# Where ScalarE copies the next image's v in its step of the third layer

## The chip, the cores and the metric

The kernel runs on one core of one Trainium2 chip. The metric is the time of one execution on the device in microseconds (us), the median of three executions.

## What the kernel computes

Four layers in a row on 16 images of 128 channels and 256 places: two convolution-like attention layers, then two layers that treat the 256 places of an image as tokens, each with an attention and a routed feed-forward part. The change touches the attention of the third layer alone. Cut to that, the reference is:

```
def _L2_attn_ref(x, gn_scale, gn_bias, w_qkv, b_qkv, w_proj, b_proj):   # 8 heads of 16
    h = group_norm(x) * gn_scale + gn_bias
    qkv = (h @ w_qkv + b_qkv).reshape(B, N, H, 3, d)
    q, k, v = (qkv[..., 0, :], qkv[..., 1, :], qkv[..., 2, :])
    scores = jnp.einsum('bnhd,bmhd->bhnm', q, k) * (1.0 / np.sqrt(d))
    attn = jax.nn.softmax(scores, axis=-1)
    vals = jnp.einsum('bhnm,bmhd->bnhd', attn, v).reshape(B, N, C)
    return vals @ w_proj + b_proj + x
```

After it each token is layer-normed and multiplied with a router's weights; these logits are made in the same stage.

## The kernel before

The kernel is written by hand: each engine has its own program, and semaphores order them. The third layer's attention is one stage between two barriers. It goes over 16 images in 4 **steps** each, 64 steps in all. In a step one pair of (128 queries, 4 heads) is scored. The order inside a step is the order of the code in each engine's `l2_step`, which gets the step of now (`cur`) and those before it: `at[2]` is the pair scored two steps ago, `at[8]` and `at[11]` the rows of eight and eleven steps ago. Each engine first runs 16 steps written out, then a loop over eight steps (two images) at a time that goes round five times, then the last steps written out. `s` is the step in the group of eight, so the fourth step of an image is `s % 4 == 3`.

What each engine does in a fourth step, in its order:

- TensorE (PE): the scores of this step (L1900); the next image's v into PSUM bank 7 (`l2_v`, L1862); the second half of probabilities times v of the image before (`l2_pv`, L1875) and two transposes of the reciprocal sums of the heads (L1880), whose end counts up `l2["pv"]`; eight transposes of the probabilities of two steps ago (L1927); the output projection of a tile of rows (L1940), which writes bank 7 too and so waits until the next image's v was copied out of it (`l2["vs"]`). The step after it begins with its own scores (L1900), then the transpose of a normed tile of rows (L1839), eight transposes (L1927) and the router's matmul (L1849).
- ScalarE (ACT): `rT2`, the copy of the heads' transposed sums (L914), which waits for `l2["pv"]`; the first half of the transposed probabilities (L924); the copy of the next image's v into `vp2` (`l2_v`, L905), which waits for the v matmul and, since `vp2` has two buffers, for `l2["pv"]` of the image that used this buffer; then four exponentials with their sums (L935). The step after it begins with the copy of the transposed rows, `raT` (L891), for which the router's matmul waits.
- VectorE (DVE): the maximum over the scores (L1322), a reciprocal (L1329), the second half of the transposed probabilities (L1336), the sum of a row tile with its residual (`row_total`, L1251), its norm (`row_norm`, L1276) and the next-but-one image's input (L1232).

The wait of the projection, in the code of TensorE:

```
if cur is not None and more:
    pe.wait_ge(l2["k"] if s % 4 == 1 else l2["vs"], b + 2)
pe.matmul(ps[:, bank, 0:C], oT2[:, r2 * P:r2 * P + P], mat("p2"), start=True, stop=True).then_inc(l2["proj"], 1)
```

Of the kernel before, what the change touches and what calls it, by code (L numbers as in the profile page):

```python
# [15 lines left out]
B, C, HW = 16, 128, 256  # L16
# [86 lines left out]
def first(i, n):  # L103

    return isinstance(i, int) and i < n
# [32 lines left out]
def build(nc, a, out):  # L138
    ctx = ExitStack()
    with ctx:  # L140
        def sb(name, shape, dt=F32):
            return ctx.enter_context(nc.sbuf_tensor(name, shape, dt))
# [163 lines left out]
        more = sb("more", [1, 1], U32)  # L306
# [86 lines left out]
        def by_key(pc, pair):  # L393

            q, h = pc // 2 % 2 * P, 4 * (pc % 2) + 2 * pair
            return pT2[:, pc // 4, :, h:h + 2, q:q + P].rearrange("p t h q -> p h t q")
# [6 lines left out]
        def row_tile(c):  # L403

            if c is None or c[1] % 2 == 0:
                return None
            return 4 * c[0] + c[1] // 2, c[1] // 2 % 2
# [7 lines left out]
        def row_banks(at, tile):  # L415

            if at[0] is None and at[3] is None:
                u = tile[1]
                return 4 + u, u, 2 + u
            return 7, 7, 7  # L420
# [329 lines left out]
        def _(act):  # L750
# [134 lines left out]
            def row_aT(call, at):  # L885
                tile = row_tile(at[11])
                if tile is not None:
                    r, u = tile
                    act.wait_ge(rn["aT"], NT * call + r + 1)
                    act.wait_ge(rn["lg"], NT * call + r)  # L890
                    act.activation(raT[:, :], ps[:, row_banks(at, tile)[1], P:2 * P], ACT.Copy).then_inc(rn["aTs"], 1)  # L891


            def l2_qk(b, u):
                act.wait_ge(l2["qk"], b + 1)
                if not isinstance(b, int) or b >= 2:
                    act.wait_ge(l2["sc"], 4 * b - 4)
                act.activation(q2[:, u, :], ps[:, 7, 0:HW], ACT.Identity, bias=vec("bq2")).then_inc(l2["q"], 1)
                act.activation(k2[:, u, :], ps[:, 7, HW:512], ACT.Identity, bias=vec("bk2")).then_inc(l2["k"], 1)

            def l2_v(b, u):
                act.wait_ge(l2["v"], b + 1)
                if not isinstance(b, int) or b >= 2:
                    act.wait_ge(l2["pv"], b - 1)
                act.activation(vp2[:, u, :, :, :].rearrange("p t a (h x) -> p (t a h) x", x=48)[:, :, 0:D2],  # L905
                               ps[:, 7, 0:HW].rearrange("p (x d) -> p x d", d=D2), ACT.Copy).then_inc(l2["vs"], 1)

            def l2_step(*at):
                cur, prev2 = at[0], at[2]
                row_aT(0, at)  # L910
                if at[4] is not None and at[4][1] % 4 == 3:
                    act.wait_ge(l2["pv"], 2 * at[4][0] + at[4][1] // 4 + 1)
                    act.wait_ge(l2["oTs"], 2 * at[4][0] + at[4][1] // 4)
                    act.activation(rT2[:, :], ps[:, 6, HW:512], ACT.Copy).then_inc(l2["rTs"], 1)  # L914
                more = cur is not None and (not isinstance(cur[0], int) or 2 * cur[0] + cur[1] // 4 + 1 < B)
                if more and cur[1] % 4 == 1:
                    l2_qk(2 * cur[0] + cur[1] // 4 + 1, 1 - cur[1] // 4)
                if prev2 is not None:
                    pk, pc = prev2
                    i, b = 8 * pk + pc, 2 * pk + pc // 4  # L920
                    act.wait_ge(l2["pT"], 8 * i + 4)
                    if pc % 4 == 0 and not first(b, 2):
                        act.wait_ge(l2["pv"], b - 1)
                    act.activation(by_key(pc, 0), ps[:, 4, :].rearrange("p (h t q) -> p h t q", h=2, t=2),  # L924
                                   ACT.Copy).then_inc(l2["pTs"], 1)
                if more and cur[1] % 4 == 3:
                    l2_v(2 * cur[0] + cur[1] // 4 + 1, 1 - cur[1] // 4)
                if cur is not None:
                    k, s = cur
                    m, u, b = 8 * k + s, s % 2, 2 * k + s // 4  # L930
                    act.wait_ge(l2["mx"], m + 1)
                    if prev2 is not None:
                        act.wait_ge(l2["pT"], 8 * (m - 1))
                    for h in range(4):
                        act.activation(p2[:, u, h, :], ps[:, 2 * u + h // 2, (h % 2) * HW:(h % 2 + 1) * HW], ACT.Exp,  # L935
                                       bias=mx2[:, u, h:h + 1], accum_out=sm2[:, u, h:h + 1]).then_inc(l2["exp"], 1)

            l2_qk(0, 0)
            act.wait_ge(setup_pool, 2)
            l2_v(0, 0)  # L940
            by_chunks(act, 11, l2_step)
            stage_end(act, 3)

# [1275 lines left out]
```

## Time and profile before

| what | value |
|---|---|
| time before, median of 3 runs | 1129.77 us (1129.5 to 1130.79) |
| the profiled execution, its own time | 1122.3 us |
| its span, first to last instruction | 1120.5 us |
| TensorE busy | 838.9 us (75%) |
| VectorE busy | 742.0 us (66%) |
| ScalarE busy | 620.1 us (55%) |
| GpSimd busy | 550.5 us (49%) |

The busy shares are means over all stages, so none of them says what bounds the stage that the change touches. That stage runs from about 293 to 540 us of the span, and its steady part, with every kind of work in it, from about 323 to 507 us. The profile names an engine's idle time by what ended it, in brackets behind an instruction: "[0.62 <-ACT arena L905]" is 0.62 us idle, ended by ScalarE's instruction of line 905. "issue" is idle time in which nothing that the profile shows was waited for. PEld are TensorE's weight loads. Fp32 matmuls have two records each.

### The profile page before, as it was taken

The page shows a single profiled execution, that of the slowest core. Times are in us where ns is not written, and L with a number is a line of the kernel's source. Part 1 is how long each engine was busy: PE and PEld are TensorE (multiplying, and loading weights), DVE is VectorE, ACT ScalarE, POOL GpSimd, SP SyncE. Part 2 cuts the span into 40 slices and gives each one's busy share as a digit, 9 for nine tenths or more (in the row PEclk, how much of TensorE's full clock was granted, in tenths as well). Part 3 has the DMA queues.
Part 4 walks back from the last instruction along what each step waited for, and adds up shares of the span by engine and source line. Part 5 has one row for each costly group of instructions (what it writes and reads, how often), then busy time and mean ns, then how long its engine had stood idle before and what let it go on. Part 6 is the DMA issues. An engine that isn't in the chain of part 4 may idle for free. (4 is left out here: it accounts for less than half of the span.)

```text
span 1120.5 us, 22738 instructions
## 1 busy us (share of the span) xinstructions
PE 838.9 (75%) x7256; PEld 644.4 (58%) x7256; DVE 742.0 (66%) x1717; ACT 620.1 (55%) x1934; POOL 550.5 (49%) x594
## 2 busy tenths in 40 slices
PE   4777775996699999997102766189999999999316
PEld 2555554775466666665101545078878888887213
DVE  6999993676477777776782000256977887786675
ACT  4899994775487777785100222156656665655000
POOL 5788882465322222222003788466666766765101
PEclk9999998999699999999555887589999999999558
DMA  8700000000000000000501333700000000000202
GB/s 267 187 6 0 0 2 1 1 0 1 1 2 1 1 0 0 0 1 2 150 3 41 57 56 43 163 2 2 2 1 0 0 0 0 1 2 1 75 1 80
DMA packets 44275, 32.24 MB, mean 29 GB/s; under 512 B 2902, under 2 KB 41078, under 8 KB 44214
## 3 DMA queue, kind: packets, MB, share of 16 engines
q1 hardware_dynamic: 38311, 27.00, 8.4%
q0 software_dynamic: 5808, 4.46, 3.0%
q8 instruction: 32, 0.52, 0.2%
q14 instruction: 28, 0.23, 0.1%
q10 hardware_dynamic: 96, 0.03, 0.0%
HBM read 18.56 MB, written 12.86 MB: 28 GB/s over the span
## 5 line engine op out<-in xcount | busy, mean ns | idle before, releaser
L1021 ACT ACTIVATE arena<-ps,arena 128x256 f32<-128x256 f32 x256 | 117.8, 472 | 36.3 <-DVE arena L1550 23.4
L2074 PEld LDWEIGHTS ps<-arena 128*128 128x128 f32 x1024 | 121.8, 192 | 15.6 <-issue 12.4
L2074 PE MATMUL ps<-arena 128*128 128x128 f32 x1024 | 127.9, 278 | 1.4 <-POOL arena L704 1.4
L2052 PE MATMUL ps<-arena,wdn 128*128 128x256 f32 x512 | 123.0, 384 | 2.2 <-POOL wdn L681 2.2
L935 ACT ACTIVATE arena<-ps,arena 128x256 f32<-128x256 f32 x256 | 118.3, 486 | 4.0 <-DVE arena L1322 3.5
L704 POOL TENSOR_TENSOR arena<-wpost,arena 128x512 f32<-128x512 f32 x64 | 66.5, 1039 | 93.0 <-DVE arena L1555 93.0
L2052 PEld LDWEIGHTS ps<-arena,wdn 128*128 128x128 f32 x512 | 94.7, 192 | 13.8 <-POOL wdn L681 2.7
L1550 DVE TENSOR_REDUCE arena<-ps 128x4 f32<-128x1024 f32 x64 | 77.9, 1218 | 31.0 <-PE ps L2052 30.8
L1322 DVE TENSOR_REDUCE arena<-ps 128x4 f32<-128x1024 f32 x64 | 78.1, 1222 | 15.7 <-PE ps L1900 15.4
L537 POOL TENSOR_TENSOR arena<-arena 128x1024 f32<-128x1024 f32 x32 | 61.1, 1909 | 35.1 <-DVE arena L1104 35.0
L1900 PE MATMUL ps<-arena 32*128 32x256 f32 x512 | 72.3, 408 | 3.2 <-ACT arena L935 2.3
L1012 ACT ACTIVATE wdn<-ps 128x512 f32<-128x512 f32 x64 | 38.1, 596 | 65.9 <-PE ps L2074 65.9
L597 POOL TENSOR_TENSOR big<-ra,const 128x128 f32 (+1 forms) x64 | 32.2, 502 | 82.6 <-DVE ra L1276 82.6
L681 POOL TENSOR_TENSOR wdn<-arena,wpre 128x512 f32<-128x512 f32 x64 | 67.9, 1062 | 1.3
L1927 PE MATMUL ps<-const,arena 128*128 128x128 f32 x512 | 67.5, 275 | 0.2 <-ACT arena L924 0.2
L1336 DVE COPY arena<-ps 128x512 f32<-128x512 f32 x64 | 43.7, 683 | 35.6 <-PE ps L1927 35.6
L1565 DVE COPY wdn<-ps 128x512 f32<-128x512 f32 x64 | 43.6, 682 | 34.9 <-PE ps L2074 34.9
L1462 DVE TENSOR_TENSOR arena<-ps,gat 128x512 f32<-128x512 f32 x8 | 5.5, 692 | 88.7 <-PE ps L1992 65.7
L1927 PEld LDWEIGHTS ps<-const,arena 128*128 128x128 f32 x512 | 57.4, 141 | 9.2 <-issue 5.9
L543 POOL TENSOR_TENSOR arena<-arena 128x1024 f32<-128x1024 f32 x32 | 61.2, 1913 | 1.2 <-DVE arena L1115 1.2
L590 POOL TENSOR_TENSOR rrs<-rve,work 128x1 f32<-128x1 f32 x64 | 34.9, 545 | 47.8 <-DVE rve L1265 47.8
L658 POOL DMA_INDIRECT sums_d<-arena,idx x32 | 50.6, 1582 | 14.2 <-issue 8.5
(322 smaller groups left out, 2170.2 us busy)
## 6 DMA issues: line engine op xcount, KB each, us to landing
rows_d<-big SPq DMA_DIRECT2D x2, 2048.0 KB, 8.7
big<-sums_d SPq DMA_DIRECT2D x4, 768.0 KB, 8.9
big<-in_x SPq DMA_DIRECT2D x4, 512.0 KB, 8.4
sums_d<-wdn SPq DMA_DIRECT2D x1, 2048.0 KB, 10.6
sums_d<-tt SPq DMA_DIRECT2D x1, 2048.0 KB, 15.5
out<-wdn SPq DMA_DIRECT2D x8, 256.0 KB, 2.1
arena<-in_wup SPq DMA_DIRECT2D x8, 170.5 KB, 2.5
wdn<-in_wdn SPq DMA_DIRECT2D x1, 1360.0 KB
```

Of the source, the lines that this page charges most:

```text
L537: pool.tensor_tensor(x, x, mx0[:, u, :].unsqueeze(2).broadcast_to([P, 16, 64]), ALU.subtract).then_inc(l0["shift"], 1)
L543: pool.tensor_tensor(x, x, sm0[:, s1 % 2, 1, :].unsqueeze(2).broadcast_to([P, 16, 64]), ALU.mult).then_inc(l0["norm"], 1)
L681: pool.tensor_tensor(qx3[:, u, t, :, :], x.unsqueeze(2).broadcast_to([P, 4, H2, QB]), wpre[:, :].unsqueeze(1).unsqueeze(3).broadcast_to([P ...
L704: pool.tensor_tensor(mix3[:, u, :, :], wpost[:, :].unsqueeze(1).broadcast_to([P, 4, P]), rc3[:, u, :].unsqueeze(2).broadcast_to([P, 4, P]) ...
L935: act.activation(p2[:, u, h, :], ps[:, 2 * u + h // 2, (h % 2) * HW:(h % 2 + 1) * HW], ACT.Exp, bias=mx2[:, u, h:h + 1], accum_out=sm2[:, ...
L1021: act.activation(p3[:, u, h, :], ps[:, 2 * u + h // 2, (h % 2) * HW:(h % 2 + 1) * HW], ACT.Exp, bias=mx3[:, u, h:h + 1], accum_out=sm3[:, ...
L1322: dve.tensor_reduce(mx2[:, u, :], ps[:, 2 * u:2 * u + 2, :].rearrange("p a (h k) -> p (a h) k", k=HW), AX.X, ALU.max, negate=True).then_in ...
L1550: dve.tensor_reduce(mx3[:, u, :], ps[:, 2 * u:2 * u + 2, :].rearrange("p a (h k) -> p (a h) k", k=HW), AX.X, ALU.max, negate=True).then_in ...
L1900: ins = pe.matmul(ps[:, 2 * u + g, v * HW:(v + 1) * HW], qm2[rows, bu, v, qt * P:qt * P + P], k2[rows, bu, :], start=True, stop=True)
L1927: pe.transpose(ps[:, 4 + h // 2, ((h % 2) * 2 + kt) * P:((h % 2) * 2 + kt + 1) * P], p2[:, pc % 2, h, kt * P:kt * P + P], ident).then_inc( ...
L2052: ins = pe.matmul(ps[:, 2 * u + t // 2, (t % 2) * HW:(t % 2 + 1) * HW], qx3[:, bu, 4 * c4 + t, :, :].rearrange("p h q -> p (h q)"), qk3[:, ...
L2074: pe.matmul(ps[:, 4 + kt, t * P:(t + 1) * P], p3[:, pc % 2, t, kt * P:kt * P + P], mix3[:, pc % 2, t, :], start=True, stop=True).then_inc( ...
```

## The change

On ScalarE, in each step, the copy of the next image's v moves from behind the copy of the transposed probabilities to the first place behind `row_aT`, so ahead of the copies of the heads' sums and of the transposed probabilities. Nothing is added or left out, and no wait is changed.

```
             def l2_step(*at):
                 cur, prev2 = at[0], at[2]
                 row_aT(0, at)
+                more = cur is not None and (not isinstance(cur[0], int) or 2 * cur[0] + cur[1] // 4 + 1 < B)
+                if more and cur[1] % 4 == 3:
+                    l2_v(2 * cur[0] + cur[1] // 4 + 1, 1 - cur[1] // 4)
                 if at[4] is not None and at[4][1] % 4 == 3:
                     act.wait_ge(l2["pv"], 2 * at[4][0] + at[4][1] // 4 + 1)
                     act.wait_ge(l2["oTs"], 2 * at[4][0] + at[4][1] // 4)
                     act.activation(rT2[:, :], ps[:, 6, HW:512], ACT.Copy).then_inc(l2["rTs"], 1)
-                more = cur is not None and (not isinstance(cur[0], int) or 2 * cur[0] + cur[1] // 4 + 1 < B)
                 if more and cur[1] % 4 == 1:
                     l2_qk(2 * cur[0] + cur[1] // 4 + 1, 1 - cur[1] // 4)
                 if prev2 is not None:
...
                     act.activation(by_key(pc, 0), ps[:, 4, :].rearrange("p (h t q) -> p h t q", h=2, t=2),
                                    ACT.Copy).then_inc(l2["pTs"], 1)
-                if more and cur[1] % 4 == 3:
-                    l2_v(2 * cur[0] + cur[1] // 4 + 1, 1 - cur[1] // 4)
                 if cur is not None:
```

ScalarE before, in the fourth step of an image (the last of the second group of eight): the end of the step before, the three copies, the exponentials. L914 is the copy of the heads' sums, L924 that of the transposed probabilities, L905 that of v.

```order
L935 ACTIVATE arena<-ps,arena 128x256 x3
L914 ACTIVATE arena<-ps 128x256 [waits l2_oTs,l2_pv]
L924 ACTIVATE arena<-ps 128x2x2x128 [waits l2_pT]
L905 ACTIVATE arena<-ps 128x16x16 [waits l2_pv,l2_v]
L935 ACTIVATE arena<-ps,arena 128x256 [waits l2_pT,l2_mx]
```

The same place now; L914 has become L917 and L924 has become L926, and the other lines keep their numbers.

```order
L935 ACTIVATE arena<-ps,arena 128x256 x3
L905 ACTIVATE arena<-ps 128x16x16 [waits l2_pv,l2_v]
L917 ACTIVATE arena<-ps 128x256 [waits l2_oTs,l2_pv]
L926 ACTIVATE arena<-ps 128x2x2x128 [waits l2_pT]
L935 ACTIVATE arena<-ps,arena 128x256 [waits l2_pT,l2_mx]
```

The copy of v stands two places further ahead, and it waits for the same count of `l2_pv` as the copy that stood first. No instruction of another engine has moved. TensorE at the same place, before and now, from the second half of probabilities times v to the first matmul of the next step:

```order
L1875 MATMUL ps<-arena 32x256 x8
L1878 ISA
L1880 MATMUL ps<-const,arena 128x128 [waits l2_rx]
L1880 MATMUL ps<-const,arena 128x128
L1922 REGISTER_ALU
L1927 MATMUL ps<-const,arena 128x128 [waits l2_pTs,l2_exp]
L1927 MATMUL ps<-const,arena 128x128 x3
L1927 MATMUL ps<-const,arena 128x128 [waits l2_pTd]
L1927 MATMUL ps<-const,arena 128x128 x3
L1940 MATMUL ps<-mats,arena 128x128 [waits l2_vs,rn_lgs,l2_oTs]
L1896 ISA [waits l2_qm,l2_k]
L1900 MATMUL ps<-arena 128x256 [waits l2_exp]
```

Nothing moved here: eight transposes still stand between the matmul that raises `l2_pv` (L1880) and the projection that waits for `l2_vs` (L1940).

## Rows read from the trace of the kernel before

**Rows 1.** Busy time in the stage's steady part; columns in the order PE, PEld, DVE, ACT, POOL.

```profile
core 0: us, PE busy (x) PEld busy (x) DVE busy (x) ACT busy (x) POOL busy (x), PEclk, DMA share, GB/s
323.00:507.00 184.00, 171.96 (x1461) 123.23 (x1458) 133.89 (x321) 144.58 (x524) 47.44 (x86) 1.00 0.00 1
```

**Rows 2.** All waits of PE in this stretch: total us, times, longest us.

```profile
PE ps L1940 <- ACT arena L905: 8.0, 13, 0.6
PE ps L1940 <- ACT arena L899: 2.4, 10, 0.2
PE ps L1900 <- issue: 1.0, 4, 0.2
```

**Rows 3.** Timeline of a fourth step and the next: start us, us, engine, line.

```profile
415.08 0.71 PE L1862 MATMUL ps<-mats,arena 128*128 128x128 f32 x4
...
417.00 1.04 PE L1927 MATMUL ps<-const,arena 128*128 128x128 f32 x8
417.28 0.39 ACT L914 ACTIVATE arena<-ps 128x256 f32<-128x256 f32 x1 [1.24 <-PE ps L1880]
417.63 0.60 ACT L924 ACTIVATE arena<-ps 128x512 f32<-128x512 f32 x1
418.07 0.69 DVE L1336 COPY arena<-ps 128x512 f32<-128x512 f32 x1 [1.23 <-PE ps L1927]
418.13 0.38 ACT L905 ACTIVATE arena<-ps 128x256 f32<-128x256 f32 x1
418.39 0.48 ACT L935 ACTIVATE arena<-ps,arena 128x256 f32<-128x256 f32 x1
418.62 0.30 PEld L1940 LDWEIGHTS ps<-mats,arena 128*128 128x128 f32 x2 [0.82 <-issue]
418.65 0.46 PE L1940 MATMUL ps<-mats,arena 128*128 128x128 f32 x2 [0.62 <-ACT arena L905]
...
419.04 1.13 PE L1900 MATMUL ps<-arena 32*128 32x256 f32 x8
...
419.28 0.29 DVE L1251 TENSOR_TENSOR tt<-ps,big 128x128 f32 x1 [0.52 <-PE ps L1940]
...
419.49 0.34 DVE L1276 TENSOR_SCALAR ra<-tt,rmv,rrs 128x128 f32 x1
...
420.10 0.23 ACT L935 ACTIVATION_READ_ACCUMULATOR arena<-ps,arena 128x1 f32 x1
...
420.10 0.33 PE L1839 MATMUL ps<-const,ra 128*128 128x128 f32 x1
...
420.47 0.28 ACT L891 ACTIVATE raT<-ps 128x128 f32<-128x128 f32 x1
...
421.04 0.30 PEld L1849 LDWEIGHTS ps<-wr,raT 128*128 128x128 f32 x2
```

**Rows 4.** Timeline, an image earlier, whose next step opens a new round of the loop.

```profile
402.24 0.38 ACT L914 ACTIVATE arena<-ps 128x256 f32<-128x256 f32 x1 [1.23 <-PE ps L1880]
...
404.39 1.13 PE L1900 MATMUL ps<-arena 32*128 32x256 f32 x8 [0.24 <-issue]
...
405.45 0.33 PE L1839 MATMUL ps<-const,ra 128*128 128x128 f32 x1
...
405.90 0.28 ACT L891 ACTIVATE raT<-ps 128x128 f32<-128x128 f32 x1 [0.53 <-PE ps L1839]
...
406.38 0.30 PEld L1849 LDWEIGHTS ps<-wr,raT 128*128 128x128 f32 x2
```

**Rows 5.** Timeline of PE in the last image, where L1940 waits for no copy.

```profile
510.66 1.09 PE L1927 MATMUL ps<-const,arena 128*128 128x128 f32 x8
...
511.59 0.49 PE L1940 MATMUL ps<-mats,arena 128*128 128x128 f32 x2
...
512.00 0.73 PEld L1900 LDWEIGHTS ps<-arena 32*128 32x128 f32 x8
512.01 1.13 PE L1900 MATMUL ps<-arena 32*128 32x256 f32 x8
```

**Rows 6.** Timeline: the last sum of four exponentials and L891 behind it.

```profile
397.11 0.24 ACT L935 ACTIVATION_READ_ACCUMULATOR arena<-ps,arena 128x1 f32 x1
397.20 0.31 ACT L891 ACTIVATE raT<-ps 128x128 f32<-128x128 f32 x1
```

More of the change, by code:

```diff
@@ L910, in l2_step @@
                 row_aT(0, at)
+                more = cur is not None and (not isinstance(cur[0], int) or 2 * cur[0] + cur[1] // 4 + 1 < B)
+                if more and cur[1] % 4 == 3:
+                    l2_v(2 * cur[0] + cur[1] // 4 + 1, 1 - cur[1] // 4)
                 if at[4] is not None and at[4][1] % 4 == 3:
@@ L914, in l2_step @@
                     act.activation(rT2[:, :], ps[:, 6, HW:512], ACT.Copy).then_inc(l2["rTs"], 1)
-                more = cur is not None and (not isinstance(cur[0], int) or 2 * cur[0] + cur[1] // 4 + 1 < B)
                 if more and cur[1] % 4 == 1:
@@ L925, in l2_step @@
                                    ACT.Copy).then_inc(l2["pTs"], 1)
-                if more and cur[1] % 4 == 3:
-                    l2_v(2 * cur[0] + cur[1] // 4 + 1, 1 - cur[1] // 4)
                 if cur is not None:
```

## The prediction

> **What bounds the kernel now.** I read the windows view first, for the stage that the change touches. In its steady part TensorE is busy 171.96 of 184 us (93%), ScalarE 144.58 (79%) and VectorE 133.89 (73%), and TensorE's granted clock is 1.00, the 2.4 GHz level [rows 1]. So TensorE, which runs its matmuls in program order, sets the pace, and what counts is each stretch in which it stands idle. The view of waits, for PE alone, lists all of these: 13 waits of the projection L1940 for ScalarE's copy of v (8.0 us, so 0.62 each), 10 waits of the other L1940 of an image for the copy of k (2.4 us), and 4 short stops at the turn of the loop (1.0 us) [rows 2]. The first is the largest, and it is the one that the change aims at. The images are those from the third to the fifteenth: in the first two no rows have reached L1940, and in the last there is no next v.
>
> The timeline then shows how one such wait comes about [rows 3]. At 417.28 ScalarE, idle for 1.24 us, is released by L1880. It copies the heads' sums (0.39), then half of the transposed probabilities (0.60), and only from 418.13 the next image's v (0.38, end 418.51). TensorE began its eight transposes at 417.00, had them done at 418.04, and stands until 418.65.
>
> **What the change does to the copy.** It keeps its two waits. The v matmul was over at 415.79 [rows 3], so that wait is met. But the buffer that the copy writes was read by the probabilities-times-v matmuls of this very step, so the copy also waits for `l2_pv`, which L1880 raises: it cannot fill the 1.24 us in which ScalarE idles. It starts when L914 started, at 417.28, 0.85 earlier than before, and ends at 417.66. A copy's end reached TensorE 0.14 later (418.51 to 418.65) [rows 3], so L1940 may start from 417.80.
>
> **The gain of one image, before other limits.** When could L1940 start without a wait? In the last image it follows its transposes with no wait: 0.93 from the start of L1927 to L1940, and 1.35 to the scores L1900 behind it [rows 5]. In the image shown it is 2.04 to L1900 (417.00 to 419.04) [rows 3]. The copy is ready at 417.80 and 0.93 after 417.00 is 417.93, so the copy is in time by 0.13, and L1900 comes **0.69** earlier (2.04 less 1.35). I take starts, not the idle of 0.62 in brackets, since in rows 5 a matmul starts 0.16 before the end shown for the one ahead of it.
>
> The Trainium skill, in Perfetto Trace Analysis under Tensor Engine Instruction (MATMUL, LD_WEIGHTS), says that the end of a TensorE record is computed and not observed. The overlap of 0.16 in the row just named agrees with it. Whoever went by those ends would give an image 0.62 at most and the thirteen 8.1 us; by the starts it is 9.0.
>
> **What is late next.** Two chains beside TensorE must come forward as well, and neither comes all the way.
>
> VectorE's sum of a row tile, L1251, waited 0.52 for L1940; before that it is held by L1336, which follows the transposes and doesn't move [rows 3]. So L1251 and the norm L1276 come 0.52 earlier, and with them the transpose L1839, which started 0.27 after L1276 ended (419.83 to 420.10).
>
> ScalarE's three copies take what they took: L914 to L924 is 0.35, L924 to the next 0.50, L905 to the next 0.26, in all 1.11 from 417.28 to the exponentials at 418.39, in either order [rows 3]. So the exponentials stay where they are, and the last sum stands at 420.10. L891 can follow it by 0.09, as it does where its data is there [rows 6]: 420.19, which is 0.28 earlier than 420.47. It then ends at 420.47, and the router's weight load L1849 can begin some 0.11 later (as L1940's load did behind the copy of v, 418.51 to 418.62), at 420.58 instead of 421.04: **0.46** earlier. This is the smallest, so it is what such an image gains; TensorE waits there some 0.2 anew, and the rest of the 0.69 is lost.
>
> Where the next step opens a round of the loop, TensorE loses 0.24 to the turn, and L891 waited 0.53 [rows 4]. It can come 0.53 earlier, at 405.37, end at 405.65, and the load of L1849 begin at 405.76, not 406.38: **0.62**. The stops at the turn tell how many such images there are, 4 [rows 2], which leaves 9.
>
> **What else moves, and costs nothing.** The heads' sums are copied 0.26 later; the multiplication on VectorE that reads them stands two steps further on, behind all that is named here. The half of the transposed probabilities starts 0.26 later, at 417.89, ends at 418.49 and can be seen at 418.63; the next transposes, which overwrite their bank, follow L1839, so not before 419.6. Should both covers be gone, the cost would be 0.26 an image. No DMA and no queue of SP or POOL has been passed. In the first two images ScalarE's sum of work is the same and nothing waits for the copy: 0.
>
> **The sum.** 9 x 0.46 + 4 x 0.62 = 4.14 + 2.48 = 6.6 us. The profiled execution took 1122.3 (span 1120.5, 1.8 around it), so it would be 1115.7. It is 7.5 under the median of the timed runs, 1129.77; I take the same difference from the median: **1123.1 us**. The stages behind only start sooner.
>
> **The rivals.**
>
> *Nothing takes its place.* If L891 or the router's weights are not held, because the exponentials come forward or the weight load is taken later than I think, each of the 13 gives 0.69: 9.0 us, 1120.8. For it: the limits rest on hundredths, and the four images at the turn have nearly the room. Against it: ScalarE's copies have no less work. Chance 0.20.
>
> *ScalarE becomes the bound.* TensorE then gains only what L891 itself can come forward: 0.28 in nine images, 0.53 in four, 4.6 us in all, 1125.1. For it: ScalarE is busy 79% of the stretch now [rows 1], and after the change its fourth step and the one after it have no idle left between the copy of v and L891. Against it: it has idle time again a step later. Also here belongs a copy of v that starts 0.2 late behind its two waits: it would eat the 0.13 of room. Chance 0.18.
>
> *The change doesn't do what it says.* The copy is put first but held by `l2_pv`. If that release came at the end of the transposes and not before them, L1940 would wait as before: 0, 1129.8. Against it: L914, with the same wait, started at 417.28, 0.76 ahead of that end [rows 3]. Chance 0.09.
>
> *Slower, by the displaced probabilities.* The copy of the transposed probabilities lies on the way of the next transposes. It decides once it is seen later than these could start; there is about 1.0 us of room (418.63 against 419.6). If the room were gone, each of 13 images would wait 0.26 more and, with L1940's wait given back by nothing, the time would be 3.4 us longer: 1133.2. Chance 0.05. The Trainium skill, in PSUM — Partial Sum Buffer under Engine vs sequencer instructions, says that ScalarE's queue is a strict FIFO, so that a copy that waits at its head holds all that stands behind it. The rows agree, L924 starting only behind L914; here the head waits for the same event as before.
>
> **How the numbers follow.** My forecast has 0.48, and with the rivals' 0.20, 0.18, 0.09 and 0.05 that is 1. A measurement can tell about 0.2% (2.3 us) from no change. Faster by more than that: the forecast and the first two rivals, 0.86; within it the third, 0.09; slower the fourth, 0.05. The range takes in 1120.8 and 1125.1 with the spread of the runs around them (0.3 below the median, 1.0 above): 1120.0 to 1126.2. It leaves out the last two cases, 0.14.
>
> **What would show it.** In the profile of the changed kernel PE's wait for L905 should be gone from the waits, the one for L899 stay at 0.2 each. In a fourth step L905 should stand right behind L1880, L1940 about 0.9 behind the first transpose, and the exponentials as far behind L1880 as before (1.1). A small new wait, 0.1 to 0.3, should stand at L1849 for L891 or at L1839 for L1276, and not in the four images at the turn. From one fourth step to the next, over a turn of the loop, it was 15.04 us (L1880's release of ScalarE at 402.24 and at 417.28 [rows 3, 4]); it should be 14.4. I am wrong if L1940 still waits, if L1927 waits for L926, or if the stage's gain is eaten behind its end.

## The result: 1.1% faster, and by more than the range allowed

The changed kernel took 1115.18 us (median of 4 runs, 1114.12 to 1120.72), the kernel before 1129.63 in the same measurement (4 runs, 1127.59 to 1130.79): a ratio of 0.9893, with an interval of 0.9871 to 0.9916. Forecast were 1123.1 us, and 1120.0 to 1126.2. The direction was right and the time lies below the range. Two later measurements of the same kernel, told with the experiments, give 1118.44 and 1119.42, which is also below it.

The profiled execution of the changed kernel took 1115.12 us, with a span of 1113.3: 7.2 less than the 1122.3 of the kernel before. That is close to the 6.6 of the prediction's sum, and it is a coincidence. The windows view shows why. Its four stretches are the stage from its first score matmul L1900 to its last, the 509 us behind it, the scores of the layer after that, and the rest to the end. First the kernel before:

```profile
core 0: us, PE busy (x) PEld busy (x) DVE busy (x) ACT busy (x) POOL busy (x), PEclk, DMA share, GB/s
293.40:517.04 223.64, 208.43 (x1744) 149.32 (x1744) 161.34 (x372) 177.73 (x646) 54.42 (x98) 0.99 0.00 1
517.04:1026.03 508.99, 372.21 (x2575) 306.12 (x2572) 298.88 (x721) 214.63 (x714) 291.72 (x307) 0.86 0.14 29
1026.03:1040.70 14.67, 10.48 (x108) 8.26 (x106) 8.58 (x32) 4.29 (x15) 5.05 (x8) 1.00 0.00 1
1040.70:1120.50 79.80, 30.77 (x153) 18.59 (x151) 53.55 (x149) 5.16 (x9) 7.64 (x10) 0.64 0.17 55
```

Then the same four stretches of the changed kernel:

```profile
293.99:507.87 213.88, 206.91 (x1745) 149.42 (x1744) 159.51 (x372) 172.81 (x646) 54.17 (x98) 0.99 0.00 1
507.87:1016.85 508.98, 372.48 (x2575) 306.74 (x2572) 299.24 (x721) 214.62 (x714) 291.75 (x307) 0.86 0.13 29
1016.85:1031.52 14.67, 10.48 (x108) 8.26 (x106) 8.57 (x32) 4.30 (x15) 5.05 (x8) 1.00 0.01 1
1031.52:1113.30 81.78, 33.00 (x153) 20.11 (x151) 53.51 (x149) 5.17 (x9) 7.63 (x10) 0.60 0.17 54
```

The stage is 9.76 us shorter (223.64 to 213.88), not 6.6. The next two stretches last the same to 0.01. The last one is 1.98 longer, and its granted clock is 0.60 where it was 0.64: the same instructions, a matmul phase at a lower clock. The stage also began 0.59 later. 9.76 less 1.98 and 0.59 is the 7.2.

The waits of PE in the stage show the step that the change aims at. They answer to [rows 2]:

```profile
engine line waited for: us in total, times, longest us
PE ps L1940 <- ACT arena L899: 2.4, 10, 0.2
PE ps L1900 <- issue: 0.9, 4, 0.2
PE ps L1839 <- issue: 0.2, 1, 0.2
```

The 13 waits for L905 (8.0 us) are gone, and the 10 for L899 stand as they were. PE itself shows no new wait worth a name. Among TensorE's weight loads there is a new one, some 28 us apart, so once in each round of two images (the views list waits from 0.15 us on):

```profile
PEld ps L1849 <- ACT raT L891: 0.8, 5, 0.2
```

The timeline of a fourth step and the one behind it, at the place that answers to [rows 3], shows the rest:

```profile
412.61 0.44 PE L1880 MATMUL ps<-const,arena 128*128 128x128 f32 x2
...
412.89 1.04 PE L1927 MATMUL ps<-const,arena 128*128 128x128 f32 x8
413.15 0.39 ACT L905 ACTIVATE arena<-ps 128x256 f32<-128x256 f32 x1 [1.21 <-PE ps L1880]
413.43 0.38 ACT L917 ACTIVATE arena<-ps 128x256 f32<-128x256 f32 x1
413.65 0.30 PEld L1940 LDWEIGHTS ps<-mats,arena 128*128 128x128 f32 x2
413.69 0.60 ACT L926 ACTIVATE arena<-ps 128x512 f32<-128x512 f32 x1
413.76 0.39 PE L1940 MATMUL ps<-mats,arena 128*128 128x128 f32 x2
...
414.08 1.13 PE L1900 MATMUL ps<-arena 32*128 32x256 f32 x8
414.17 0.49 ACT L935 ACTIVATE arena<-ps,arena 128x256 f32<-128x256 f32 x1
...
414.57 0.28 DVE L1251 TENSOR_TENSOR tt<-ps,big 128x128 f32 x1
414.76 0.34 DVE L1276 TENSOR_SCALAR ra<-tt,rmv,rrs 128x128 f32 x1
...
415.16 0.33 PE L1839 MATMUL ps<-const,ra 128*128 128x128 f32 x1
...
415.87 0.24 ACT L935 ACTIVATION_READ_ACCUMULATOR arena<-ps,arena 128x1 f32 x1
415.97 0.32 ACT L891 ACTIVATE raT<-ps 128x128 f32<-128x128 f32 x1
...
416.33 0.30 PEld L1849 LDWEIGHTS ps<-wr,raT 128*128 128x128 f32 x2 [0.16 <-ACT raT L891]
```

L905 stands right behind L1880's release, and L917 and L926 (the old L914 and L924) follow. L1940 starts 0.87 behind the first transpose and the scores 1.19; before, it was 1.65 and 2.04 [rows 3]. L891 starts 3.08 behind that transpose (3.47 before), and the load of L1849 3.44 (4.04 before).

### The profile page after: what moved, and what is told of

It reads as the page before. It is cut to its first block and busy times, and to the rows that moved or that the text cites. A ratio compares the mean times of both kernels' runs of the same rounds, so it can differ in the third digit from the quotient of the medians.

```text
span 1113.3 us, 22738 instructions
## 1 busy us (share of the span) xinstructions
PE 840.4 (75%) x7256; PEld 647.1 (58%) x7256; DVE 740.7 (67%) x1717; ACT 614.9 (55%) x1934; POOL 550.3 (49%) x594
## 5 line engine op out<-in xcount | busy, mean ns | idle before, releaser
L1900 PE MATMUL ps<-arena 32*128 32x256 f32 x512 | 72.3, 408 | 3.0 <-ACT arena L935 2.1
L1927 PE MATMUL ps<-const,arena 128*128 128x128 f32 x512 | 67.7, 275 | 0.2 <-ACT arena L926 0.2
L1927 PEld LDWEIGHTS ps<-const,arena 128*128 128x128 f32 x512 | 57.0, 141 | 9.4 <-issue 5.9
L935 ACT ACTIVATION_READ_ACCUMULATOR arena<-ps,arena 128x1 f32 x256 | 57.8, 226 | 0.0
```

The costliest lines, as they stand in the source:

```text
L1900: ins = pe.matmul(ps[:, 2 * u + g, v * HW:(v + 1) * HW], qm2[rows, bu, v, qt * P:qt * P + P], k2[rows, bu, :], start=True, stop=True)
L1927: pe.transpose(ps[:, 4 + h // 2, ((h % 2) * 2 + kt) * P:((h % 2) * 2 + kt + 1) * P], p2[:, pc % 2, h, kt * P:kt * P + P], ident).then_inc( ...
```

## The experiments

Three questions were open. First, how much the change is worth: the first measurement says 12.1 us by its ratio (1.07% of 1129.63), the stage's trace 9.8, the pair of profiles 7.2. Second, whether what the stage saves reaches the end of the kernel one for one, or whether the stages behind it give part back or add to it. Third, what bounds a fourth step now. Each expectation names the theories that it sets against each other.

**The kernel before, again (b1_before).** No edit.

> The kernel before, once more, for more runs of it and a second trace. Theory 1 (the change takes some 7 us out of its stage, and the rest of the measured difference of 12 to 14 us is TensorE's clock in other stages, which differs from run to run): the runs fall into two groups some 6 to 7 us apart, near 1122 and near 1129, the longer ones at a lower mean granted clock (0.88 against 0.89); the stage from 323 to 507 us has the same length in this trace as in the first one, to 0.3 us, whatever the run's total. Theory 2 (the change is worth 12 to 14 us and the first profiled execution of the kernel before was short in the very stage): the stage's steady part is some 5 to 7 us longer in this trace than in the first.

Measured: 1128.61 us (12 runs, 1126.72 to 1131.38) against 1129.15 for the kernel before in the runs shared by this comparison (17 runs, 1124.55 to 1132.22); ratio 1.0004, interval 0.9990 to 1.0017. So a difference of zero is measured as zero. But single runs of one kernel lie 7.7 us apart. The trace shows where. The windows view of this execution, for the stage and for the last part:

```profile
294.62:518.23 223.61, 208.42 (x1745) 149.34 (x1744) 161.25 (x372) 177.44 (x646) 54.41 (x98) 0.99 0.00 1
1044.00:1124.90 80.90, 32.44 (x152) 19.87 (x151) 53.51 (x149) 5.16 (x9) 7.64 (x10) 0.60 0.17 54
```

The stage takes 223.61, as in the first trace (223.64). The last part takes 80.90 and not 79.80, at a granted clock of 0.60 and not 0.64, with no edit at all. That part's difference between the two profiles of the result thus says little about the change. Of theory 1 the unchanged length of the stage came true, and longer runs do have the lower clock (0.881 to 0.884 in the four above 1130, 0.885 to 0.889 in the others); but its two groups did not show: no run of the twelve is near 1122. Theory 2, a longer stage in this trace, falls.

**The changed kernel, again (b1_after, b2_after).** No edit; two measurements, each beside its own runs of the kernel before.

> The changed kernel once more. Theory 1: runs near 1115 and some near 1121 to 1122, the longer ones at a lower clock, and the stage is 7.2 us shorter than that of before in both traces. Theory 2: all runs near 1115 or below and no second group; the difference of the medians stays at 12 to 14 us.

> The changed kernel a third time, to narrow the interval. Theory 1 (the stage saves 9.7 us, as counted in the traces from L1880 to L1880, and all else is run-to-run clock): the stage is again 180.8 us from the first L1880 to the fourteenth, against 189.7 before, and the difference of the medians over all runs comes near 10 us. Theory 3 (the shorter stage also shifts the later stages to a better place against TensorE's clock): the difference stays at 11 us or more.

Measured: 1118.44 (6 runs, 1115.81 to 1120.57), ratio 0.9905 [0.9885, 0.9924]; and 1119.42 (6 runs, 1116.97 to 1121.53), ratio 0.9920 [0.9895, 0.9945], the kernel before at 1128.9 (17 runs). All 16 runs of the changed kernel together lie between 1114.12 and 1121.53, their middle at 1118.3, which is 10.6 less than 1128.9. From the first L1880 of the stage to its fourteenth it takes 180.78 us here and 180.81 in the second, 180.78 in the first trace, against 189.73 in the kernel before; this stretch holds twelve of the thirteen images that gain. So the saving in the stage repeats to 0.03 us. It is more than the 7.2 that theory 1 of the first of these expectations took from the pair of profiles, and the six runs there lie spread from 1115.81 to 1120.57, not in two groups; nor did the 12 to 14 of its theory 2 stay. In the third measurement the medians differ by 9.5 (1128.9 less 1119.42), which is with theory 1 there and below the 11 that theory 3 asked for, though its interval reaches that far (0.9895 is 11.9 us). The 14.5 between the medians of the first measurement does not repeat: three of its four runs were among the quickest of the sixteen. In one of the traces part of the spread falls into the stage's own beginning, where the granted clock is lower:

```profile
294.55:510.94 216.39, 209.57 (x1744) 151.72 (x1744) 159.57 (x372) 173.24 (x646) 54.30 (x98) 0.98 0.00 1
```

216.39 and not 213.88 for the same work, at 0.98 and not 0.99, while first to fourteenth L1880 inside it take their 180.78. Up to the first L1880 it is 24.24 us at a clock of 0.79, in the first trace 21.71 at 0.90, which is the whole difference.

**v in second place (b1_v_second).** The copy of v behind the heads' sums and ahead of the transposed probabilities:

```diff
-                if more and cur[1] % 4 == 3:
-                    l2_v(2 * cur[0] + cur[1] // 4 + 1, 1 - cur[1] // 4)
                 if at[4] is not None and at[4][1] % 4 == 3:
...
                     act.activation(rT2[:, :], ps[:, 6, HW:512], ACT.Copy).then_inc(l2["rTs"], 1)
+                if more and cur[1] % 4 == 3:
+                    l2_v(2 * cur[0] + cur[1] // 4 + 1, 1 - cur[1] // 4)
```

> The copy of v in the second place: behind the copy of the heads' sums, still ahead of the transposed probabilities. By my working it starts some 0.3 us later than in the first place and is seen by TensorE 0.1 to 0.2 us after the projection could start, so the projection waits for it again by 0.1 to 0.3 in 13 images; but in nine of these the router's matmul, which waits for ScalarE's copy of the rows, has that room anyway: the stage is 0 to 2 us longer than that of the changed kernel. If instead being first is what counts (nothing of the gain without it), it is 4 us or more longer.

Measured: 1119.19 us (6 runs, 1115.44 to 1122.23), ratio 0.9908 [0.9884, 0.9933], which no measurement here tells from the changed kernel's. The trace does. Its timeline of a fourth step:

```profile
416.31 1.04 PE L1927 MATMUL ps<-const,arena 128*128 128x128 f32 x8
416.59 0.39 ACT L915 ACTIVATE arena<-ps 128x256 f32<-128x256 f32 x1 [1.23 <-PE ps L1880]
416.87 0.38 ACT L905 ACTIVATE arena<-ps 128x256 f32<-128x256 f32 x1
417.14 0.60 ACT L926 ACTIVATE arena<-ps 128x512 f32<-128x512 f32 x1
417.36 0.30 PEld L1940 LDWEIGHTS ps<-mats,arena 128*128 128x128 f32 x2 [0.26 <-issue]
...
417.39 0.46 PE L1940 MATMUL ps<-mats,arena 128*128 128x128 f32 x2
```

The copy of v ends at 417.25, L1940 starts 0.14 later, and that is 1.08 behind the first transpose: the copy decides again, 0.21 later than in the changed kernel (0.87). First to fourteenth L1880 take 182.04, so 1.26 more than changed and 7.7 less than before. That lies in the 0 to 2 us that were expected. Most of the gain comes from passing the long copy of the probabilities; the heads' sums are worth the rest. It also confirms the prediction's 0.14 between a copy's end and L1940 [rows 3].

**The heads' sums a step later (b1_rt_late, b2_rt_late).** If ScalarE's first copies hold L891 and L1849, one copy less in the fourth step should let them come sooner. From the changed kernel, the copy of the heads' sums is taken a step later, behind the copy of the transposed probabilities:

```diff
-                if at[4] is not None and at[4][1] % 4 == 3:
-                    act.wait_ge(l2["pv"], 2 * at[4][0] + at[4][1] // 4 + 1)
...
                                    ACT.Copy).then_inc(l2["pTs"], 1)
+                if at[5] is not None and at[5][1] % 4 == 3:
+                    act.wait_ge(l2["pv"], 2 * at[5][0] + at[5][1] // 4 + 1)
+                    act.wait_ge(l2["oTs"], 2 * at[5][0] + at[5][1] // 4)
+                    act.activation(rT2[:, :], ps[:, 6, HW:512], ACT.Copy).then_inc(l2["rTs"], 1)
```

> The changed kernel, with the copy of the heads' sums taken out of the fourth step and put into the next step behind the transposed probabilities. It tests the limit on ScalarE that I gave: if the copy of the rows is held by ScalarE's work in the fourth step, the exponentials there and that copy come 0.26 us earlier, the wait of the router's weight load for it is gone, and the stage is 1 to 2 us shorter than the changed kernel's. If VectorE's norm holds the chain alone, or the next step's exponentials come later for it, it is 0 to 1 us longer.

> The changed kernel with the heads' sums copied one step later, again: its stage was 0.47 us shorter than the changed kernel's in the trace. Expected 0.5 us faster than the changed kernel in the stage's trace, which the medians can't tell.

Measured: 1117.63 us (6 runs), ratio 0.9903 [0.9882, 0.9925], and 1117.02 (6 runs), 0.9903 [0.9879, 0.9926]: no difference from the changed kernel that these runs can tell. In the trace first to fourteenth L1880 take 180.31 and 180.23, so 0.47 and 0.58 less than changed; 1 to 2 were expected of it, so this expectation was too large. The timeline of the first of them, a fourth step and the next:

```profile
414.02 1.04 PE L1927 MATMUL ps<-const,arena 128*128 128x128 f32 x8
414.28 0.39 ACT L905 ACTIVATE arena<-ps 128x256 f32<-128x256 f32 x1 [1.22 <-PE ps L1880]
414.65 0.60 ACT L922 ACTIVATE arena<-ps 128x512 f32<-128x512 f32 x1
...
416.95 0.30 ACT L891 ACTIVATE raT<-ps 128x128 f32<-128x128 f32 x1
...
417.30 0.30 PEld L1849 LDWEIGHTS ps<-wr,raT 128*128 128x128 f32 x2
```

L891 starts 2.67 behind L905 (2.82 in the changed kernel), and the load of L1849 no longer waits for it. ScalarE did hold this place, but by about 0.1 an image in one image of each round. It is not what bounds the changed kernel: TensorE is, busy for 206.91 of the stage's 213.88 us.

**Nine copies more at the stage's end (b2_padded).** The changed kernel with nine copies on VectorE behind the stage's last step. They read the dead probabilities and write dead buffers, so nothing is computed from them:

```diff
             by_chunks(dve, 11, l2_step)
+            flat = p2.rearrange("p u h k -> p (u h k)")
+            for i in range(9):
+                dve.tensor_copy(
...
             stage_end(dve, 3)
```

> The changed kernel, with nine copies of dead tiles on VectorE at the end of the stage, which every engine waits for: some 5 to 9 us of plain idle time, read from the trace. It leaves the stage's gain and moves the later stages back to about where they stood before. Theory 1: slower than the changed kernel by just what the copies take in the trace, to 1.5 us. Theory 3: slower by more than that, by 3 us or more.

Measured: 1123.96 us (12 runs, 1120.9 to 1128.26), ratio 0.9965 [0.9947, 0.9983]; that is 4.5 more than the changed kernel's 1119.42 in the same comparison by the medians, 5.1 by the two ratios. The timeline groups the nine copies in one row, and shows what stands behind them:

```profile
533.42 0.19 DVE L1285 TENSOR_TENSOR lg<-ps,rb 128x32 f32<-128x32 f32 x1 [1.57 <-PE ps L1854]
533.53 5.23 DVE L1355 COPY arena<-arena 128x1024 f32<-128x1024 f32 x9
538.89 1.22 DVE L1373 TENSOR_REDUCE arena<-lg 128x32 f32<-128x1024 f32 x1
```

In the changed kernel the same two stand next to each other:

```profile
528.96 0.19 DVE L1285 TENSOR_TENSOR lg<-ps,rb 128x32 f32<-128x32 f32 x1 [1.57 <-PE ps L1849]
529.30 1.22 DVE L1368 TENSOR_REDUCE arena<-lg 128x32 f32<-128x1024 f32 x1
```

From L1285 to the reduction it is 5.47 us with the copies and 0.34 without, so 5.1 us were put in at the end of the stage. They come out at the end of the kernel as 4.5 to 5.1, which is one for one as closely as these runs can tell; the scatter of the 12 and the 6 runs leaves some 2 us of room either way (an estimate from their times). From the reduction to the end of the span the two traces take 583.51 and 584.00. So the 3 us or more on top that theory 3 asked for are not there; a smaller effect is not excluded.

**v behind the exponentials (b2_v_last).** From the kernel before, the other way: the copy of v last in its step, 1.82 later than it stood (four exponentials):

```diff
-                if more and cur[1] % 4 == 3:
-                    l2_v(2 * cur[0] + cur[1] // 4 + 1, 1 - cur[1] // 4)
...
                                        bias=mx2[:, u, h:h + 1], accum_out=sm2[:, u, h:h + 1]).then_inc(l2["exp"], 1)
+                if more and cur[1] % 4 == 3:
+                    l2_v(2 * cur[0] + cur[1] // 4 + 1, 1 - cur[1] // 4)
```

> The suspected cost made larger: the kernel before, with the copy of v put last in the step, behind the four exponentials. The copy then ends at 420.33 in the terms of the step shown in the rows, not at 418.51, so if the projection's wait for it is what sets the pace, TensorE waits 1.8 us more in each of 13 images: the stage is 21 to 25 us longer than before (about 1151). If the wait were covered by something else ending as late, it would be less than 10 us longer.

Measured: 1192.4 us (6 runs, 1190.1 to 1194.52), ratio 1.0568 [1.0541, 1.0595]: 63.5 longer, not 21 to 25. The waits of PE:

```profile
PE ps L1940 <- ACT arena L905: 31.7, 13, 2.4
```

This is what was expected: 31.7 less the 8.0 of before is 23.7, and 13 x 1.82 is 23.7. The copy comes as much later as what was put ahead of it on ScalarE takes. (The Trainium skill, in PSUM — Partial Sum Buffer under Engine vs sequencer instructions, calls ScalarE's queue a strict FIFO; this trace agrees to 0.1 us.) What was not expected is behind the wait. The windows view, for three stretches around the first of the long waits, which the timeline further down shows, and for one behind the third (at 379.67):

```profile
326.00:337.00 11.00, 9.04 (x84) 6.14 (x82) 6.49 (x13) 8.88 (x35) 1.99 (x3) 1.00 0.00 1
337.00:347.00 10.00, 9.19 (x36) 6.81 (x37) 5.20 (x13) 3.67 (x14) 1.51 (x3) 0.55 0.01 2
347.00:357.00 10.00, 9.15 (x82) 6.53 (x81) 5.57 (x13) 7.16 (x26) 2.43 (x4) 0.94 0.00 0
380.00:390.00 10.00, 9.73 (x81) 7.17 (x81) 7.94 (x19) 6.91 (x24) 3.35 (x6) 1.00 0.01 2
```

and the timeline, with a score matmul of the same shape ahead of the wait and behind it:

```profile
331.35 1.13 PE L1900 MATMUL ps<-arena 32*128 32x256 f32 x8
...
337.81 0.56 PE L1940 MATMUL ps<-mats,arena 128*128 128x128 f32 x2 [2.44 <-ACT arena L905]
...
338.30 2.07 PE L1900 MATMUL ps<-arena 32*128 32x256 f32 x8
```

Behind the first of these waits, in which TensorE idles 2.44 us, the granted clock is 0.55 in the next 10 us: mostly the lower level of 1.2 GHz, eight scores taking 2.07 and not 1.13, and 36 matmul records standing where 82 to 84 stand on either side. But not every wait is followed by it: behind the third the clock stays at 1.00. First to fourteenth L1880 take 241.76, which is 52.0 more than before. Of the twelve images in this stretch five lose 1.81 to 1.84 us, so the longer wait and no more, and seven lose 6.0 to 6.6. The twelve longer waits are 21.8 us, so some 30 us, more than half, go with the lower clock. All of the 63.5 lies in this stage: first to sixteenth L1880 take 64.1 us more. Why five images kept the clock stays open.

## Why the prediction was wrong, point by point

**What held.** TensorE set the pace; the wait for L905 is gone in all thirteen images; the copy could not start before L1880's release, and did start with it (0.54 behind L1880's start); the ten waits for L899 stayed; in the stage's steady part nothing waits for the displaced probabilities or heads' sums; a small wait at L1849 for L891 appeared, and not in the images at the turn. Over a turn, from one copy released by L1880 to the next, 15.04 us became 14.10 (399.05 to 413.15), where 14.4 was named. The rivals with a wait left in place, or slower, had nothing in the trace.

**What failed: the sizes.** The prediction's sum was 6.6 us for thirteen images. Measured from one L1880 to the next, eight images gained 0.59 to 0.71 (5.27 together), one 0.80 and four 0.86 to 0.88 (3.48): 9.55, with 0.2 more at the stage's two ends. The step that failed is "What is late next": its limit for the nine images between the turns was sized too low, at 0.46, where they gained 0.59 to 0.80, and its limit for the four at the turn, 0.62, was not there, where they gained 0.86 to 0.88. The term ahead of it was small too.

- *The gain of an image before other limits, 0.69.* It took the spacing without a wait, 1.35, from the last image [rows 5], where L1940 starts 0.93 behind the transposes and the scores 0.42 behind L1940. That row is of the image's second step, not of a fourth. In a fourth step it is 0.87 also in the kernel before, in the last image (518.62 to 519.49). In the changed kernel it is 0.87 and 0.32, so 1.19. The raw gain is 0.85 (2.04 less 1.19).
- *VectorE: L1839 0.52 earlier.* The lag of 0.27 between L1276's end and L1839 [rows 3] was read as the time of a release. It was not: in the changed kernel L1839 starts 0.06 behind that end (415.10 to 415.16). Before, TensorE was still at its scores, of which L1839 stands 1.06 to 1.08 behind the start in both kernels. So L1839 came 0.83 earlier. L1276 came 0.62 earlier, not 0.52, and in the image shown VectorE held L1839 by 0.02 at most.
- *ScalarE: L891 0.28 earlier, L1849 0.46.* The three copies were said to take 1.11 in either order. They take 1.02 (413.15 to 414.17), since the long copy costs 0.48 and each short one 0.26 to 0.28 to the next start. The 0.35 from L914 to L924 was more than the copy: the long copy stood 0.63 behind the first of the transposes that it copies, as it does again in b1_rt_late with one copy less ahead of it (414.02 to 414.65), so it was waiting for them; in the changed kernel it comes at 0.80. L891 comes 0.39 earlier, not 0.28. The load of L1849, put at 0.11 behind L891's end, starts 0.04 behind it where it truly waits. Together 0.60 in place of 0.46; such an image then gains some 0.07 more on its way to the next L1880 (0.67 in the one shown).
- *The images at the turn, 0.62.* They were capped by the same two prices. Nothing held them: their weight load follows its transposes as closely as before, and they gain the raw 0.86 and no less. Here are their rows, which answer to [rows 4]:

```profile
398.79 1.04 PE L1927 MATMUL ps<-const,arena 128*128 128x128 f32 x8
...
400.28 1.13 PE L1900 MATMUL ps<-arena 32*128 32x256 f32 x8 [0.22 <-issue]
...
401.87 0.32 ACT L891 ACTIVATE raT<-ps 128x128 f32<-128x128 f32 x1
...
402.27 0.30 PEld L1849 LDWEIGHTS ps<-wr,raT 128*128 128x128 f32 x2
```

L1849 stands 3.48 behind L1927, 4.34 before (402.04 to 406.38). Of the nine images between the turns, five show the wait of 0.16 at L1849 for L891, and the first one of 0.13; taking these away too was worth 0.5 us. In the last two TensorE idles 0.15 ahead of L1839 instead, for a cause that the traces don't settle, and one, at 0.80, has neither.

So the mechanism was the forecast's, between the turns at least: a limit at L1849 where it was named, with its sizes too small. The rival "Nothing takes its place", at 9.0 us and a chance of 0.20, comes nearer in its number, but by luck: it gives all thirteen the raw gain, which at the measured 0.85 would be 11.1 us, and eight of the thirteen fell well short of that, at 0.59 to 0.71. *ScalarE becomes the bound*, at 4.6 us, was lower still: it took L891's gain for the image's, and the image shown gained 0.67 where L891 gained 0.39. The sentence for the first of these rivals was the right one to weigh: the limits rested on hundredths, and the spacing of the copies, the lag behind L1276 and the lag behind L891 were all taken at their late end.

**From the stage to the clock on the wall.** Of the 4.8 us between 1123.1 and the 1118.3 of all sixteen runs, 3.2 are the stage (9.8 less 6.6); some 0.9 is the base, 1129.77 being above the 1128.9 of the latest comparison; the rest, some 0.7, is within what runs differ by. That the first measurement showed 1115.18 is three quick runs. Their mean granted clock was 0.890 to 0.891, that of the fourth run 0.881. The traces show the clock to differ in stretches outside the changed steps (0.60 against 0.64 in the last part; 0.79 against 0.90 ahead of the stage's first L1880). That this made the three quick fits, but is not shown, and why the clock differs from run to run stays open.

The Trainium skill's remark that the ends of TensorE's records are computed (Perfetto Trace Analysis, Tensor Engine Instruction (MATMUL, LD_WEIGHTS)) bore out here: thirteen idles of 0.62 made 8.1 us, and the stage gained 9.8; in the changed kernel L1940 starts 0.17 before the end shown for the transposes ahead of it (413.76 against 413.93). Starts measure such a gain, idle in brackets does not.

## What to carry to other kernels

Where an engine at its limit waits for one of several copies that a shared event releases, put that copy first behind the event; the order of the others may cost nothing. Take the lag of a release only from a place where the consumer shows a wait, and the spacing without a wait from the same step of the program: a gap behind a producer can simply be the consumer's own queue. To size one change of under 1%, compare the changed stretch between two marks in both traces, and let many timed runs decide only whether it reaches the end.

## What the runs showed of the hardware

Idle of TensorE can cost more than its length. Waits of 0.62 us once an image left the granted clock of the stage at 0.99 to 1.00. With waits of 2.44 us at the same places it was 0.55 in the ten us behind the first and 1.00 in those behind the third, and in seven of twelve images the loss was 4.2 to 4.8 us beyond the 1.8 of the longer wait, 30 us in all. Runs of one kernel on one chip spread over 7.7 us (0.7%) in one comparison and 8.1 in the other, and of the six runs of b1_v_second the three with a mean granted clock of 0.883 to 0.884 took 1121.5 to 1122.23, the three with 0.887 to 0.890 took 1115.44 to 1116.87.
